# A graph-network kernel on one core: edge attributes picked by one-hot matmuls on TensorE instead of gathers by GpSimd

## The chip, the cores and the metric

The kernel runs on one core of one Trainium2 chip. The metric is the device time of a launch in microseconds, median of several runs; lower is better. Engines are named as in the profile: PE is TensorE, DVE is VectorE, ACT is ScalarE, POOL is GpSimd, SP is SyncE.

## The reference

206,250 edges join 6,250 nodes; edges are sorted by `dst`. Each edge has 40 attributes, a distance and two node numbers. Cut to what matters:

```python
h = relu(layernorm(x))
gate = silu(edge_attr @ W1.T + b1) @ W2.T + b2          # one row of 48 per edge
adapt = sum(emb[z[src]] * (emb[z[dst]] @ adaptW.T), -1)  # one number per edge
cw = where(distance < 6.0, 0.5 * (cos(pi * distance / 6.0) + 1.0), 0.0)
msg = (gate + adapt) * h[dst] * (cw * mult[dst])
agg = segment_sum(msg, src) / segment_sum(mult[dst], src)
x = x + layernorm(h + agg)
# then five steps of a normalised propagation over the same edges (in + self loops)
out = x + propagate(relu(layernorm(x)), edge_index, steps=5, alpha=0.8)
```

Distances run from 0 to 30, so that four edges in five have `cw` = 0 and add nothing to `agg`. Only the edges within the cutoff ("kept") need a gate.

## The kernel before, in words

The program has four stages: set-up (to about 280 us), the **rounds** (to about 1,685 us), the **tiles** (to about 2,074 us), and the propagation, in which PE multiplies a stored matrix of edge counts five times over (to the end).

Through the rounds and the tiles runs a second job, the **turns**: 200 of them (`turn`), each of which counts edges of 16 windows. DVE builds four one-hot tiles (L1060 to L1065: `hot_tile`, `hot_low`, two `hot_mult`), PE multiplies them (16 matmuls L913, 16 of L919 into `ps_tot`, 16 of L913), and ACT takes the counts out of PSUM (L845), twice two instructions. PE's turn waits for DVE's (`c_one`). DVE's turn waits for PE's turn before the last one (`c_cnt`), so DVE may be ahead by one turn.

A **round** handles 16 chunks of 128 edges, of which about a fifth are kept. There are 101 (`PAIRS`). It compacts them into 4 x 128 slots: DVE compares each edge's place among the kept ones with 256 column numbers (`hot`, L1073), and PE multiplies these one-hots with seven facts of an edge (`facts`, chunk number, tile, destination, partition, low bits of the source, cut in two halves), 32 matmuls of 7 columns (L926). DVE takes the result out (`moved`, L1113) and works out from it the row numbers of the kept edges (`kept`, L1118), by which POOL gathers the attributes from DRAM (L800, four indirect DMAs a round). PE transposes them (L962, f32), ACT copies them (L855), PE multiplies by W1 (L984, f32), ACT applies silu (L877), PE multiplies by W2 (L972, f32). Beside this, PE spreads the destinations across columns (L953), DVE makes a one-hot of them (`hot_dst`, L1094), PE picks the features of the destination (L934) and works out the place of the row in a table sorted by source (`ranks`, L939 to L944); DVE and ACT put an output row together (L1105, L872), and POOL stores it by four indirect DMAs (L796).

The order of work is written out by hand. A round has four **points** (k = 0 to 3) on each engine, and `over_all` places five rounds into a **block** of eight turns. `POINTS` spreads the 20 points, so that after turns 0 to 7 come the points (0,1,2), (3,0), (1,2,3), (0,1), (2,3,0), (1,2), (3,0,1), (2,3). We call a turn with the points behind it a **slot**. Each engine runs its list strictly in order: PE's next turn stands behind its points, and so does DVE's. Different points of one iteration work for different rounds (`i + 3` is compacted while `i` is stored). `sem` names ahead of waits: `f_...` in rounds, `g_...` in tiles.

In the **tiles** (49), spread over the last 33 turns in three points each, the rows of a source tile are read back (L773), DVE makes a one-hot of the source (L1131, `hot_src`), PE transposes it (L1007), ACT copies it (L885), PE picks embeddings (L1025), DVE forms the message (L1139 to L1147), the message is split into three bf16 parts, and PE sums (24 matmuls, L1016). The split alternates: ACT copies the first part (L895), DVE subtracts (L1150), ACT copies the second (L898), DVE subtracts (L1135).

## Time and profile before

| | us |
|---|---|
| median of 3 runs (2722.06 to 2724.52) | 2724.23 |
| the profiled execution, its own time | 2718.84 |
| its span | 2717.1 |
| PE busy | 2079.2 (77%) |
| DVE busy | 1554.3 (57%) |
| POOL busy | 1118.2 (41%) |
| ACT busy | 749.0 (28%) |
| mean granted TensorE clock | 0.703 |

Busy times are sums over the span; the granted clock is a share of full speed, and in this profile it takes two levels, 0.5 and 1.0 (1.2 and 2.4 GHz). The end of a matmul is modelled and overlaps the next, so that PE's time for a group is read from its start to the start of the next.

### The profile page before, as it was taken

To read this page: it belongs to the slowest core of one execution; us is meant where nothing else is said; L and a number is where in the kernel's file an instruction comes from. 1 tells how busy PE (TensorE), PEld (TensorE's weight loads), DVE (VectorE), ACT (ScalarE), POOL (GpSimd) and SP (SyncE) were. 2 spreads that over 40 slices of the span, in tenths; PEclk is the share of its full clock that TensorE was granted. 3 is DMA by queue.
4 is the path that set the end of the run, shared out by engine and by line. 5 is a ranking of instruction groups with operands and counts; after the bars stand their busy time and mean duration, and the time that the engine had idled before them with its cause. 6 is when DMAs were issued, how large, how long until landed. Compare 5 with 4: busy or idle time off the path is not lost. (4 is left out here: it accounts for less than half of the span.)

```text
span 2717.1 us, 80432 instructions
## 1 busy us (share of the span) xinstructions
PE 2079.2 (77%) x31661; PEld 1732.0 (64%) x31661; DVE 1554.3 (57%) x3056; ACT 749.0 (28%) x1753; POOL 1118.2 (41%) x921
## 2 busy tenths in 40 slices
PE   2202898989898989989898997666652499999997
PEld 2200666667666666666666766555542499999997
DVE  4628866666666666666666774766767622222222
ACT  0204333333333333333333333444442000000000
POOL 3760477676767676767676774000000000000000
PEclk9999865565656565656555655555555699999998
DMA  8951121121212121212111122222221599999996
GB/s 253 346 139 24 36 61 57 52 60 50 63 44 67 42 71 37 74 33 76 37 59 53 56 63 89 74 97 97 67 95 41 202 365 342 348 366 347 375 345 229
DMA packets 149121, 361.97 MB, mean 133 GB/s; under 512 B 68521, under 2 KB 76553, under 8 KB 148601
## 3 DMA queue, kind: packets, MB, share of 16 engines
q1 hardware_dynamic: 119072, 312.84, 32.8%
q0 software_dynamic: 29776, 45.27, 6.2%
q8 instruction: 198, 3.24, 0.5%
q14 instruction: 75, 0.61, 0.1%
HBM read 255.83 MB, written 102.19 MB: 132 GB/s over the span
## 5 line engine op out<-in xcount | busy, mean ns | idle before, releaser
L796 POOL DMA_INDIRECT by_tile<-outrow,sidx x404 | 515.4, 1276 | 267.0 <-issue 125.1
L1461 PE MATMUL ps_u<-u_hl,ring 128*128 128x96 f16 (+1 forms) x12005 | 538.9, 208 | 84.0 <-DVE u_hl L1514 69.8
L1461 PEld LDWEIGHTS ps_u<-u_hl,ring 128*128 128x128 fp8e4 x12005 | 538.0, 98 | 84.7 <-issue 84.7
L845 ACT ACTIVATE full<-counts 128x392 fp8e4<-128x392 f32 x800 | 354.2, 494 | 762.0 <-PE counts L913 753.8
L800 POOL DMA_INDIRECT ag<-in_attr,kept x404 | 475.8, 1178 | 214.0 <-issue 102.6
L913 PEld LDWEIGHTS counts<-hot_tile,hot_low 64*128 64x128 f16 x6400 | 277.5, 113 | 323.6 <-issue 179.0
L913 PE MATMUL counts<-hot_tile,hot_low 64*128 64x49 f16 x6400 | 322.4, 210 | 209.5 <-DVE hot_mult L1065 170.7
L919 PE MATMUL ps_tot<-hot_mult,hot_low 128*128 128x98 f16 x3200 | 282.7, 269 | 8.7 <-issue 8.7
L919 PEld LDWEIGHTS ps_tot<-hot_mult,hot_low 128*128 128x128 f16 x3200 | 240.3, 133 | 22.0 <-issue 9.8
L1062 DVE TENSOR_TENSOR hot_low<-cols,e_low 128x2048 f16<-128x2048 f16 x200 | 243.7, 1218 | 0.0
L1073 DVE TENSOR_TENSOR hot<-cols,place 128x4096 f16<-128x4096 f16 x101 | 230.6, 2283 | 0.0
L1065 DVE TENSOR_TENSOR hot_mult<-hot_tile,e_mult 128x784 f16<-128x784 f16 x400 | 207.3, 559 | 0.0
L1104 DVE CAST sidx<-pos_f 128x4 int32<-128x4 f32 x101 | 18.4, 182 | 309.4 <-PE bank_a L926 271.6
L1529 DVE TENSOR_TENSOR t_sb<-ps_u,low_sum 128x192 f32<-128x192 f32 x70 | 23.2, 331 | 292.1 <-ACT low_sum L1431 292.1
L984 PE MATMUL bank_d<-attr_sb,w1s 40*48 40x512 f32 x202 | 188.7, 1034 | 0.0
L926 PE MATMUL bank_a<-facts,hot 128*128 (+1 forms) x3232 | 172.6, 171 | 1.6
L1431 ACT ACTIVATE low_sum<-ps_u 128x192 f32<-128x192 f32 x70 | 21.8, 311 | 542.3 <-PE ps_u L1461 542.3
L926 PEld LDWEIGHTS bank_a<-facts,hot 128*128 128x128 f16 x3232 | 141.5, 102 | 30.7 <-issue 2.0
L972 PEld LDWEIGHTS bank_a<-w2s,hid 49*128 49x128 f32 x808 | 135.8, 251 | 35.9 <-issue 35.9
L972 PE MATMUL bank_a<-w2s,hid 49*128 49x48 f32 x808 | 150.0, 340 | 0.9 <-ACT hid L877 0.9
L934 PEld LDWEIGHTS bank_b<-dwin,hot_dst 128*128 128x128 bf16 x1212 | 80.7, 140 | 97.4 <-issue 95.0
L1060 DVE TENSOR_TENSOR hot_tile<-cols,e_tile 128x784 f16<-128x784 f16 x200 | 111.6, 558 | 21.3 <-issue 21.3
(267 smaller groups left out, 2414.4 us busy)
## 6 DMA issues: line engine op xcount, KB each, us to landing
ring<-counts_d SPq DMA_DIRECT2D x245, 784.0 KB, 5.9
counts_d<-full SPq DMA_DIRECT2D x50, 784.0 KB
by_tile<-zrows SPq DMA_DIRECT2D x14, 1848.0 KB, 19.9
win<-by_tile SPq DMA_DIRECT2D x98, 264.0 KB, 2.9
ag<-in_attr,kept POOLq DMA_INDIRECT x404
by_tile<-outrow,sidx POOLq DMA_INDIRECT x404
dwin<-by_dst SPq DMA_DIRECT2D x101, 60.0 KB
by_dst<-drow SPq DMA_DIRECT2D x1, 2940.0 KB, 21.0
```

The lines of the kernel that those rows point to most:

```text
L796: pool.indirect_dma_start(by_tile[c // 2][:, :], bass.IndirectOffsetOnAxis(ap=sidx[:, b, c:c + 1], axis=0), outrow[:, b, c, :], None).then ...
L800: pool.indirect_dma_start(ag[:, b, c, :], None, attr, bass.IndirectOffsetOnAxis(ap=kept[:, b, c:c + 1], axis=0)).then_inc(f_gath[b], 16)
L845: last = nc.scalar.activation(full[:, slot, h, :, w0:w0 + 8], counts[:, i, 0:8 * TILES].rearrange("p (w t) -> p t w", w=8), ACT.Copy, scal ...
L913: last = nc.tensor.matmul(counts[:, w // 8, (w % 8) * TILES:(w % 8 + 1) * TILES], hot_low[edges, t % 2, w // 2, :, w % 2], hot_tile[edges, ...
L919: nc.tensor.matmul(ps_tot, hot_low[:, t % 2, w // 2, :, w % 2], hot_mult[:, t % 2, w // 2, :, :, w % 2], start=False, stop=False)
L926: last = nc.tensor.matmul(ps_moved[:, c, :], hot[:, k // 2, (c % 2) * P:(c % 2 + 1) * P, k % 2], facts[:, at(q * (2 * BATCH) + k), :].rear ...
L972: last = nc.tensor.matmul(ps_gate[:, c, :], hid[:, c * P:(c + 1) * P], w2s[:], start=True, stop=True)
L984: nc.tensor.matmul(ps_h[0:H, :], w1s[:], attr_sb[:], start=True, stop=True).then_inc(f_h, 1)
L1062: V.tensor_tensor(hot_low[:, t % 2], columns(half, P), pairs(e_low[:, bass.ds(col, WPT)], half, P), ALU.is_equal)
L1065: last = V.tensor_tensor(hot_mult[:, t % 2, :, k], hot_tile[:, t % 2], pairs(e_mult[k][:, bass.ds(col, WPT)], half, TILES), ALU.mult)
L1073: V.tensor_tensor(hot[:], columns(BATCH, ROOM), pairs(flat[:, bass.ds((i + 3) * (2 * BATCH), 2 * BATCH)], BATCH, ROOM), ALU.is_equal).then ...
L1461: last = nc.tensor.matmul(ps_u[k][:, j - j0, 0:wide], ring[:, j, t * P:(t + 1) * P], u_hl[:, it % 2, t, 0:wide], start=(t == 0), stop=(t = ...
```

## The change

Three edits. (1) In the rounds the attributes are no longer gathered. SP loads the attributes of a round's 16 chunks as they lie (`attr_of`, one DMA of 128 x 640 f32). DVE and ACT split them into three bf16 parts (`rest`, `low`; ACT copies two parts and the facts), and PE compacts 3 x 40 attributes and six facts at once (`move`): 16 matmuls with the 126 columns of parts and facts as the stationary operand and 128 columns of one-hot as the moving one. Each chunk writes a band of 128 slots at a fixed place in 512 (`BANDS`), between two matmuls of zeros over the whole bank. `hot` is therefore half as wide. The result is transposed already: there is no gather, no transpose, no `kept`. ACT copies it to bf16 (`chosen`), PE takes the facts out of it (4 small matmuls), spreads destinations in one matmul and multiplies by W1 in three bf16 matmuls.
(2) The points are rearranged: which piece stands at which k changes on every engine (below). (3) In the tiles DVE makes all three parts of the message itself, by subtracting the upper halves of its f32 numbers, and ACT's two copies go. `hot_src` has its own tile.

```diff
-ROOM = 2 * P
+ROOM = P
+SPAN = 4 * P
 PAIRS = BATCHES // 2
+KEPT = 0.2003
+BANDS = [max(round(KEPT * P * (k + 0.5)) - P // 2, 0) for k in range(BATCH)]
+BANDS += [SPAN // 2 + first for first in BANDS]
...
+                def attr_of(q, b):
+                    sp.dma_start(raw[:, b].rearrange("p c r -> p (c r)"), attr_r[at(q)].rearrange("o p e -> p (o e)")).then_inc(f_raw[b], 16)
...
-                def move(q):
-                    for c in range(4):
-                        for i in range(BATCH):
-                            k = (c // 2) * BATCH + i
-                            last = nc.tensor.matmul(ps_moved[:, c, :], hot[:, k // 2, (c % 2) * P:(c % 2 + 1) * P, k % 2],
-                                                    facts[:, at(q * (2 * BATCH) + k), :].rearrange("p a k -> p (a k)"),
-                                                    start=(i == 0), stop=(i == BATCH - 1))
-                    last.then_inc(f_move, 1)
...
+                def move(b):
+                    nc.tensor.matmul(bank_a[0:WIDE, :], zero_b[:, 0:WIDE], zero_b[:, 0:1].to_broadcast([P, SPAN]), start=True, stop=False)
+                    for k in range(2 * BATCH):
+                        nc.tensor.matmul(bank_a[0:WIDE, BANDS[k]:BANDS[k] + ROOM], parts[:, b, k, :], hot[:, k // 2, :, k % 2], start=False, stop=False)
+                    nc.tensor.matmul(bank_a[0:WIDE, :], zero_b[:, 0:WIDE], zero_b[:, 0:1].to_broadcast([P, SPAN]), start=False, stop=True).then_inc(f_move, 1)
...
+                    if k == 0 and inside(i, 2):
+                        pe.wait_ge(f_hot, i + 3)
+                        pe.wait_ge(f_fa, i + 3)
+                        pe.wait_ge(f_low, i + 3)
+                        if not (isinstance(i, int) and i < -1):
+                            pe.wait_ge(f_ids, i + 2)
+                        move(b)
+                    if k == 1 and inside(i, 1):
+                        pe.wait_ge(f_hott, i + 2)
+                        pe.wait_ge(f_win[1 - b], every(i + 1, 1 - b, 16))
+                        if not (isinstance(i, int) and i < 0):
+                            pe.wait_ge(f_m1, i + 1)
+                        features(1 - b)
+                        if not (isinstance(i, int) and i < 0):
+                            pe.wait_ge(f_run, i + 1)
+                        pe.wait_ge(f_ids, i + 2)
+                        ranks(1 - b)
+                    if k == 2 and inside(i, 2):
+                        pe.wait_ge(f_ev, i + 3)
+                        for c in range(4):
+                            last = nc.tensor.matmul(ps_fact[:, c, :], chosen[:, b, c * P:(c + 1) * P], ident_b[0:WIDE, 3 * R:WIDE], start=True, stop=True)
+                        last.then_inc(f_fact, 1)
+                        if not (isinstance(i, int) and i < -1):
+                            pe.wait_ge(f_hott, i + 2)
+                        nc.tensor.matmul(bank_c[:], ident_b[0:WIDE, 3 * R + 1:3 * R + 2].to_broadcast([WIDE, P]), chosen[:, b, :],
+                                         start=True, stop=True).then_inc(f_acr, 1)
+                        if not (isinstance(i, int) and i < -1):
+                            pe.wait_ge(f_hid, i + 2)
+                        else:
+                            pe.wait_ge(f_w1, 1)
+                        for h in range(3):
+                            last = nc.tensor.matmul(ps_h[0:H, :], w1x[:, h, :], chosen[0:3 * R, b, :], start=(h == 0), stop=(h == 2))
+                        last.then_inc(f_h, 1)
+                    if k == 3 and inside(i, 1):
+                        pe.wait_ge(f_hid, i + 2)
+                        pe.wait_ge(f_hmc, i + 2)
+                        pe.wait_ge(f_ej, i + 2)
                         pe.sem_inc(s_mark, 1)
-                        nc.tensor.matmul(ps_h[0:H, :], w1s[:], attr_sb[:], start=True, stop=True).then_inc(f_h, 1)
-                    if k == 3 and inside(i, 2):
-                        pe.wait_ge(f_hott, i + 3)
-                        pe.wait_ge(f_win[b], every(i + 2, b, 16))
-                        if not (isinstance(i, int) and i < -1):
-                            pe.wait_ge(f_ej, i + 2)
-                        features(b)
-                        if not (isinstance(i, int) and i < -1):
-                            pe.wait_ge(f_run, i + 2)
-                        ranks(b)
+                        for c in range(4):
+                            last = nc.tensor.matmul(ps_gate[:, c, :], hid[:, c * P:(c + 1) * P], w2s[:], start=True, stop=True)
+                        last.then_inc(f_gate, 1)
...
+                    if k == 0 and inside(i, 0):
+                        dve.wait_ge(f_gate, i + 1)
+                        dve.wait_ge(f_hmc, i + 1)
+                        if not (isinstance(i, int) and i < 2):
+                            for s in range(2):
+                                dve.wait_ge(f_put[s], i * 32 - 32)
+                        dve.wait_ge(f_posf, i + 1)
+                        V.tensor_tensor(outrow[:, b, :, 0:H], ps_gate, early[:, b, :, 0:H], ALU.mult).then_inc(f_m1, 1)
+                        V.tensor_copy(sidx[:, b].rearrange("p (s m) -> p s m", s=2), pos_f[:, b]).then_inc(f_pos, 1)
                     if k == 0 and inside(i, 3):
+                        dve.wait_ge(f_raw[1 - b], every(i + 3, 1 - b, 16))
+                        if not (isinstance(i, int) and i < -2):
+                            dve.wait_ge(f_fa, i + 3)
+                            dve.wait_ge(f_low, i + 3)
+                        V.tensor_tensor(rest_e, raw[:, 1 - b], raw_up[:, 1 - b], ALU.subtract).then_inc(f_rest, 1)
+                        if not (isinstance(i, int) and i < -1):
+                            dve.wait_ge(f_move, i + 2)
+                        dve.wait_ge(f_rest, i + 4)
+                        V.tensor_tensor(parts[:, 1 - b, :, 2 * R:3 * R], rest_e, rest_up, ALU.subtract).then_inc(f_low, 1)
+                    if k == 1 and inside(i, 3):
                         if not (isinstance(i, int) and i < -2):
                             dve.wait_ge(f_move, i + 3)
-                        V.tensor_tensor(hot[:], columns(BATCH, ROOM), pairs(flat[:, bass.ds((i + 3) * (2 * BATCH), 2 * BATCH)], BATCH, ROOM),
-                                        ALU.is_equal).then_inc(f_hot, 1)
...
+                        V.tensor_tensor(hot[:], cols_b[:].unsqueeze(1).to_broadcast([P, BATCH, ROOM, 2]),
+                                        pairs(flat[:, bass.ds((i + 3) * (2 * BATCH), 2 * BATCH)], BATCH, ROOM), ALU.is_equal).then_inc(f_hot, 1)
...
+                    if k == 3 and inside(i, 2):
+                        dve.wait_ge(f_fact, i + 3)
+                        if not (isinstance(i, int) and i < 0):
+                            dve.wait_ge(f_ej, i + 1)
+                            dve.wait_ge(f_rank, i + 1)
+                        here = moved[:, b]
+                        V.tensor_copy(here, ps_fact[:, :, 0:3]).then_inc(f_m16, 1)
+                        V.tensor_reduce(cut_k[:, b, :, 0], ps_fact[:, :, 3:6], AX.X, ALU.add)
+                        dve.wait_ge(f_m16, i + 3)
+                        V.tensor_tensor(hot_place[:, b], places_c[:].unsqueeze(1).unsqueeze(1).to_broadcast([P, 2, 2, PLACES]),
+                                        here.rearrange("p (s m) k -> p s m k", s=2)[:, :, :, 0:1].to_broadcast([P, 2, 2, PLACES]),
+                                        ALU.is_equal).then_inc(f_ids, 1)
+                        dve.wait_ge(f_acr, i + 3)
                         if not (isinstance(i, int) and i < -1):
-                            dve.wait_ge(f_ej, i + 2)
-                            dve.wait_ge(f_at, i + 2)
-                            dve.wait_ge(f_rank, i + 2)
-                        here = moved[:, 1 - b]
...
+                    if k == 3 and inside(i, 3):
+                        act.wait_ge(f_rest, i + 4)
+                        if not (isinstance(i, int) and i < -1):
+                            act.wait_ge(f_move, i + 2)
+                        nc.scalar.activation(parts[:, 1 - b, :, 0:R], raw_up[:, 1 - b], ACT.Copy)
+                        nc.scalar.activation(parts[:, 1 - b, :, R:2 * R], rest_up, ACT.Copy)
+                        nc.scalar.activation(parts[:, 1 - b, :, 3 * R:WIDE], facts[:, at((i + 3) * (2 * BATCH), 2 * BATCH), :], ACT.Copy).then_inc(f_fa, 1)
...
+                        msg, rest, last = (left[:, i % 2, :, c, :] for c in range(3))
                         V.tensor_tensor(msg, rows[:, r, :, H:2 * H], logit[:].to_broadcast([P, 8, H]), ALU.mult).then_inc(g_lh, 1)
                         dve.wait_ge(g_lh, i + 1)
                         V.tensor_tensor(msg, msg, rows[:, r, :, 0:H], ALU.add).then_inc(g_msg, 1)
-                    if k == 2 and 0 <= i < TILES:
-                        dve.wait_ge(g_hi, i + 1)
-                        V.tensor_tensor(msg, msg, msg3[:, i % 2, :, 0, :], ALU.subtract).then_inc(g_r, 1)
+                        dve.wait_ge(g_msg, i + 1)
+                        V.tensor_tensor(rest, msg, upper[:, i % 2, :, 0, :], ALU.subtract).then_inc(g_r, 1)
+                        dve.wait_ge(g_r, i + 1)
+                        V.tensor_tensor(last, rest, upper[:, i % 2, :, 1, :], ALU.subtract).then_inc(g_lo, 1)
```

The slot of points (3,0) on DVE, with what an instruction waits for; `f_move`, `f_fact`, `f_gate`, `f_acr` and `f_feat` come from PE. Before (the row above belongs to point 2):

```order
199 L1094 TENSOR_SCALAR hot_dst<-bank_c,pidx_f 128x512 [waits f_feat,f_acr]
200 L1113 CAST moved<-bank_a 128x28 [waits f_at,f_rank,f_ej,f_move]
201 L1115 TENSOR_TENSOR cut_k<-moved 128x4 [waits f_m16]
202 L1116 TENSOR_TENSOR hot_place<-places_c,moved 128x200
203 L1118 SCALAR_TENSOR_TENSOR kept<-moved 128x4
204 L1073 TENSOR_TENSOR hot<-cols,place 128x4096 [waits f_move]
205 L1060 TENSOR_TENSOR hot_tile<-cols,e_tile 128x784 [waits c_cnt]
206 L1062 TENSOR_TENSOR hot_low<-cols,e_low 128x2048
```

and now, in the changed kernel:

```order
206 L1125 CAST moved<-bank_a 128x12 [waits f_fact]
207 L1126 TENSOR_REDUCE cut_k<-bank_a 128x4
208 L1128 TENSOR_TENSOR hot_place<-places_c,moved 128x200 [waits f_m16]
209 L1134 TENSOR_SCALAR hot_dst<-bank_c,pidx_f 128x512 [waits f_feat,f_acr]
210 L1088 TENSOR_TENSOR outrow<-bank_b,early 128x4x48 [waits f_posf,f_hmc,f_gate]
211 L1089 CAST sidx<-pos_f 128x4
212 L1095 TENSOR_TENSOR win<-win 128x640 [waits f_low,f_fa,f_raw1]
213 L1099 TENSOR_TENSOR win<-win 128x16x40 [waits f_rest,f_move]
214 L1071 TENSOR_TENSOR hot_tile<-cols,e_tile 128x784 [waits c_cnt]
215 L1073 TENSOR_TENSOR hot_low<-cols,e_low 128x2048
```

`outrow`, which needs the gate, moved from point 2 to point 0 and stands directly ahead of DVE's turn; `hot` moved from point 0 to point 1. The gate itself stood at PE's point 0 and stands at point 3 now. PE in a slot of points (3,0,1) before, from its turn on:

```order
L913 MATMUL counts<-hot_tile,hot_low 128x49 x16
L934 MATMUL bank_b<-dwin,hot_dst 128x80 x12
L939 MATMUL bank_e<-run,ident 128x300
L940 MATMUL bank_e<-base_c,ident 128x2x100
L942 MATMUL bank_e<-hot_place,ones 128x2x100
L943 MATMUL bank_e<-hot_place,ones 128x2x50
L944 MATMUL bank_e<-hot_place,below 128x2x100
L953 MATMUL bank_c<-ident,moved 128x128 x4
L962 MATMUL bank_d<-ident,ag 40x128 x4
L972 MATMUL bank_a<-w2s,hid 128x48 x4
L926 MATMUL bank_a<-facts,hot 128x7 x32
```

and the same slot now:

```order
L925 MATMUL counts<-hot_tile,hot_low 128x49 x16
L995 MATMUL bank_b<-w2s,hid 128x48 x4
L935 MATMUL bank_a<-zero_b 126x512
L937 MATMUL bank_a<-hot,win 126x128 x16
L938 MATMUL bank_a<-zero_b 126x512
L943 MATMUL bank_b<-dwin,hot_dst 128x80 x12
L948 MATMUL bank_e<-run,ident 128x300
L949 MATMUL bank_e<-base_c,ident 128x2x100
L951 MATMUL bank_e<-hot_place,ones 128x2x100
L952 MATMUL bank_e<-hot_place,ones 128x2x50
L953 MATMUL bank_e<-hot_place,below 128x2x100
```

The gate leads, the compaction is wide, features and ranks end the slot instead of starting it. In the tiles, on DVE, one tile of the changed kernel:

```order
751 L1145 CAST low_b<-win 128x8 [waits g_hot,g_agg,g_in0]
752 L1147 TENSOR_TENSOR hot_src<-cols_b,low_b 128x1024 [waits g_low]
753 L1152 TENSOR_TENSOR along<-bank_a,win 128x256 [waits g_ei]
754 L1154 TENSOR_REDUCE logit<-along 128x8 [waits g_prod]
755 L1159 TENSOR_TENSOR win<-win,logit 128x8x48 [waits g_agg,g_log]
756 L1161 TENSOR_TENSOR win<-win 128x8x48 [waits g_lh]
757 L1163 TENSOR_TENSOR win<-win 128x8x48 [waits g_msg]
758 L1165 TENSOR_TENSOR win<-win 128x8x48 [waits g_r]
```

Before, the two last subtractions waited for ACT (`g_hi`, `g_mid`); now all four message instructions wait for DVE's own.

## Rows read from the trace of the kernel before

**Rows 1.** Windows: PE, PEld, DVE, ACT, POOL busy (x count), PEclk, DMA share, GB/s.

```profile
400.00:1600.00 1200.00, 1080.24 (x12664) 814.07 (x12662) 793.89 (x1532) 429.17 (x1092) 859.72 (x702) 0.58 0.19 56
1690.00:2070.00 380.00, 225.64 (x4253) 202.53 (x4252) 261.33 (x516) 162.47 (x369) 0.00 (x0) 0.54 0.25 81
2150.00:2717.00 567.00, 533.55 (x11933) 532.62 (x11930) 144.07 (x444) 21.79 (x70) 0.00 (x0) 0.97 0.92 339
```

**Rows 2.** Groups of instructions, 400 to 1,400 us: busy us, mean ns, idle before.

```profile
L1073 DVE TENSOR_TENSOR hot<-cols,place 128x4096 f16<-128x4096 f16 x74 | 169.0, 2283 | 0.0
L1062 DVE TENSOR_TENSOR hot_low<-cols,e_low 128x2048 f16<-128x2048 f16 x118 | 143.8, 1218 | 0.0
...
L1094 DVE TENSOR_SCALAR hot_dst<-bank_c,pidx_f 128x512 bf16<-128x512 f32 x73 | 54.5, 746 | 57.9 <-PE bank_c L953 57.2
...
L1080 DVE TENSOR_TENSOR early<-bank_b,cut_k 128x192 f32<-128x192 f32 x73 | 25.6, 351 | 17.4 <-PE bank_b L934 17.4
```

**Rows 3.** Timeline of PE: start us, busy us, instruction, idle before and releaser.

```profile
817.47 0.61 PE L953 MATMUL bank_c<-ident,moved 128*128 128x128 f16 x4
...
818.86 1.94 PE L972 MATMUL bank_a<-w2s,hid 49*128 49x48 f32 x8
820.74 1.54 PE L926 MATMUL bank_a<-facts,hot 128*128 x32
822.20 1.94 PE L984 MATMUL bank_d<-attr_sb,w1s 40*48 40x512 f32 x2
825.64 0.84 PE L913 MATMUL counts<-hot_tile,hot_low 64*128 64x49 f16 x16 [1.50 <-DVE hot_mult L1065]
...
828.61 0.98 PE L934 MATMUL bank_b<-dwin,hot_dst 128*128 128x80 bf16 x12
829.39 0.45 PE L939 MATMUL bank_e<-run,ident 128*128 128x300 f16 x1
...
830.22 0.63 PE L953 MATMUL bank_c<-ident,moved 128*128 128x128 f16 x4
...
831.63 1.09 PE L972 MATMUL bank_a<-w2s,hid 49*128 49x48 f32 x8
832.56 0.59 PE L913 MATMUL counts<-hot_tile,hot_low 64*128 64x49 f16 x16
...
834.74 0.61 PE L926 MATMUL bank_a<-facts,hot 128*128 x5
```

**Rows 4.** Windows around the same stretch, columns as in rows 1.

```profile
828.60:832.50 3.90, 3.90 (x35) 3.23 (x34) 3.80 (x8) 1.48 (x3) 2.99 (x4) 0.61 0.17 50
832.50:836.00 3.50, 3.15 (x66) 2.68 (x66) 0.08 (x1) 1.95 (x7) 2.86 (x3) 0.87 0.13 31
836.00:840.00 4.00, 4.00 (x37) 2.13 (x35) 2.44 (x8) 1.27 (x4) 3.02 (x3) 0.50 0.15 31
```

**Rows 5.** Timeline of all engines: features end on PE, DVE takes them.

```profile
1619.93 0.39 PE L939 MATMUL bank_e<-run,ident 128*128 128x300 f16 x1
...
1620.17 0.36 DVE L1080 TENSOR_TENSOR early<-bank_b,cut_k 128x192 f32<-128x192 f32 x1 [1.20 <-PE bank_b L934]
```

**Rows 6.** Timeline of DVE: one turn, from start to start.

```profile
1625.66 0.56 DVE L1060 TENSOR_TENSOR hot_tile<-cols,e_tile 128x784 f16<-128x784 f16 x1
...
1628.23 2.28 DVE L1073 TENSOR_TENSOR hot<-cols,place 128x4096 f16<-128x4096 f16 x1
```

**Rows 7.** Waits in the tiles, 1,690 to 2,074 us: us, times, longest.

```profile
DVE win L1150 <- ACT win L895: 70.0, 40, 3.2
...
DVE win L1135 <- ACT win L898: 28.6, 11, 3.3
```

**Rows 8.** Groups of the tiles, same stretch, columns as in rows 2.

```profile
L885 ACT ACTIVATE src_hot<-bank_c 128x512 bf16<-128x512 f32 x49 | 29.3, 597 | 57.0 <-PE bank_d L1007 57.0
...
L1147 DVE TENSOR_TENSOR win<-win 128x384 f32<-128x384 f32 x49 | 27.3, 558 | 1.7
```

**Rows 9.** Timeline of DVE in set-up: facts written one column in seven.

```profile
231.20 6.42 DVE L625 TENSOR_TENSOR facts<-cut,facts 128x1616 f16<-128x1616 f32 x1
```

More of the change, by code:

```diff
@@ L490, in gnn_kernel @@
             cols2 = sb("cols2", [P, ROOM, 2], F16)
-            place = sb("place", [P, BATCHES, BATCH], F16)
-            facts = sb("facts", [P, CHUNKS, 7], F16)
+            place = sb("place", [P, PAIRS, 2, BATCH], BF)
+            facts = sb("facts", [P, CHUNKS, 6], BF)
+            zero_b = sb("zero_b", [P, P], BF)
             in_range = sb("in_range", [P, 1])
@@ L746, in _ @@
             def _(sp):
-                sp.dma_start(w1s[:], w1t).then_inc(s_load, 16)
+                for k in range(3):
+                    sp.dma_start(w1s[k * R:(k + 1) * R, :], w1t).then_inc(s_load, 16)
                 sp.dma_start(b1s[:], b1).then_inc(s_load, 16)
@@ L824, in point @@
                             put(i, b, 2 * s + 1)
-                    if k == 3 and inside(i, 3):
-                        for c in range(2, 4):
-                            gather(1 - b, c)
                 pool.wait_ge(f_zero, 16 * 2 * SEARCH)
```

258 lines of the change are left out of this document (103 added, 155 removed).

## The prediction, as put on record

> **What bounds the kernel now.** I read the windows by stage first. In the rounds PE is busy 1080 of 1200 us and DVE 794, at a granted clock of 0.58, which is mostly the lower of the two levels (1.2 GHz); in the propagation the same engine runs at 0.97 [rows 1]. So the rounds are bound by PE's list, and by the level of its clock. The groups give the pace: 118 turns and 74 rounds in 1,000 us [rows 2], so a block of eight turns and five rounds takes 8/118 x 1000 = 68 us, a round 13.6. The timeline of PE shows how little it waits: from 817.47 to 824.1 its points follow one another, and the 1.50 us ahead of the turn at 825.64, for DVE's `hot_mult`, is one of its few gaps [rows 3]. The window table says where the higher level comes from: it begins while PE does features, ranks, spreading and transposes without a gap (828.6 to 832.5, clock 0.61, busy throughout), holds over the next turn (0.87), and is gone in 836 to 840, after the compaction of 7 columns [rows 4]. In the tiles nobody is busy: PE 226 and DVE 261 of 380 us [rows 1]. There DVE waits 70.0 + 28.6 us for ACT's two copies of the message [rows 7].
>
> **Prices on PE, at the lower level.** From start to start: a turn 825.64 to 828.61 = 2.97; features 0.78; ranks, 1,000 columns, 829.39 to 830.22 = 0.83, or 0.83 ns a column; the gate 818.86 to 820.74 = 1.88; the 32 narrow matmuls 1.46; W1 in f32 about 1.9; spreading with transposes 817.47 to 818.86 = 1.39 [rows 3]. A round's points before: 1.39 + 1.88 + 1.46 + 1.9 + 1.61 = 8.2.
> New, by the column price: point 0, two matmuls of zeros at 512 columns, 0.86, and 16 of 128 columns at 0.107; a stationary operand of 126 columns has no row, so I take 0.12 for each: 2.75 (bounds: 2.57 if the load hides fully; 4.6 if each costs what an f32 load of 128 columns does, 1.88/8 = 0.23). Point 1, features and ranks, 1.61 as before. Point 2: four tiny matmuls 0.2, spreading 0.43, W1 three times 0.43: 1.9. Point 3, the gate: 1.88. Sum 8.1. **The work of PE stays what it was.** What goes (gathers, transposes, f32 W1) is paid back in wide matmuls.
>
> **Prices on DVE.** A turn takes 1625.66 to 1628.23 = 2.57 [rows 6]. `hot` falls from 2.28 to the 1.22 of the equally large `hot_low` [rows 2]. The split adds two subtractions of 640: from 192 elements at 351 ns [rows 2] and 384 at 558 [rows 8] one costs 558 + 256 x 1.08 = 0.83. So the points are: 0, `outrow` 0.3, `sidx` 0.1, two subtractions 1.6, together 2.0; 1, `hot` 1.15; 2, three small ones of about 0.35, 1.0; 3, `hot_dst` 0.66 and three small ones 0.5, 1.15. Sum 5.3 a round, against some 4.9 before. ACT gains three copies at point 3, from 597 ns for 512 elements [rows 8] about 0.65 + 0.65 + 0.25, 1.6 a round (0.3 either way). DVE starts 0.24 after PE's last matmul (1619.93 to 1620.17) [rows 5].
>
> **What moves.** This decides. Before, DVE's points 0, 1 and 3 needed PE's results of two points ago or older, so DVE ran ahead and its turn was ready when PE came to it. Now each DVE point k needs PE's point k-1: `hot` the compaction, `early` the features, `moved` the facts, `outrow` the gate. DVE's turn stands behind the last of them, and PE's next turn waits for DVE's. PE has only its own last point to cover DVE's last point and turn. A slot then lasts, from PE's turn on: PE's turn and points but the last, + 0.24, + DVE's last point, + 2.7. Slot (3,0): 2.97 + gate 1.88 + 0.24 + 2.0 + 2.7 = 9.8, where PE works 8.4. Slot (3,0,1): PE's point 0 must wait for ACT's copies, which stand behind ACT's counts (turn 2.97, ACT's last counts 1.1 behind it, copies 1.6: 5.7), ends at 8.4, `hot` + 0.24 + 1.15, turn 2.7: 12.5. Walked the same way from the first to the eighth:
> new 11.0, 9.8, 9.4, 9.8, 11.7, 8.2, 12.5, 7.2: 79.6 us a block;
> old 11.0, 7.8, 8.4, 7.7, 9.7, 7.7, 9.3, 6.5: 68.1.
> The walk of the old one meets the measured 68, which is my reason to trust it. Some of its time was at the higher clock and some was lost elsewhere; the two cancelled.
> With all at the higher level (a turn 832.56 to 834.74 = 2.18, held up by ACT, the gate 0.93 [rows 3], columns at half the price) the new block comes to 65.3, since DVE and ACT don't get faster.
>
> **The clock.** Before, about 16% of the time was at the higher level (0.58). Now points 0, 1 and 2 stream wide columns without a gap, as the stretch did that raised it in [rows 4], and for longer; but each slot ends in 1 to 2.5 us of idle PE and has a gate of narrow f32 in it, and it was behind such stretches that the clock fell. I expect more rises, each short: a granted clock of about 0.65, 30% of the time at the higher level, a third of the way from 79.6 to 65.3: **75 us a block**. That is 7 more than now; 101 rounds with ramps at both ends count as some 18.5 blocks: **+130 us**.
> The Trainium skill ("TensorE: Matmul & The Clock Gate", "Weight-path perf modes") says that the fast load of weights needs all 128 columns in a type other than f32; an operand of 126 columns would miss it. No row here shows such a load in 16 bits. Its figure for a plain load (columns / 1.2 ns, 105 ns) would, as an estimate, hide behind a wide matmul at the lower level and bind only at the higher one, 0.8 us a round.
>
> **Tiles.** 49 tiles in 33 turns, 384 us, 11.6 a slot. ACT's copies go; DVE keeps as many subtractions of the same size (0.56 [rows 8]). Per tile DVE then needs 0.8 for the one-hot and 3.2 for the message: with 1.5 tiles and a turn 8.5 us a slot. The next wait is for PE: one-hot, transposes 0.9, two copies by ACT 1.1 (0.6 each, [rows 8]), embeddings 1.1. In slots with two messages DVE waits for the second embeddings behind PE's turn (11.3 to 12.4), in others not (6.5 to 7.4); over the pattern of 11 slots 9.6. 33 x (11.6 - 9.6) = **-65 us** (bounds -99, all waits of [rows 7]; and -30 if row loads come late).
>
> **Set-up.** Writes of one column in seven are slow, 6.42 us for `facts` [rows 9]; one on DVE stays, behind one more wait for ACT, and `place` is now made in f32. W1 is split before the first turn. I take +5 (0 to 12). The propagation is untouched.
> Sum on the profiled execution: 2718.8 + 130 - 65 + 5 = 2789. The median of the three runs lies 5.4 above it; this is within the rounding of the terms, and I say **2790**.
>
> **Rivals.**
> (a) DVE gets no more in the way than before: the lag of one point is covered, PE's sum decides, and it is unchanged. For it: PE's and DVE's loads, both under the slot's length. Against: the order of waits in the change. Rounds +0, tiles -65, set-up +5: 2724 - 60 = **2664**. It holds from the point where a slot's idle time falls under 0.5 us. Chance 0.19.
> (b) The wide matmuls keep PE at the higher level throughout: 65.3 a block, 18.5 x -2.7 = -50, tiles -75 as PE is faster there too: **2600**. For it: the propagation's 0.97 under dense matmuls [rows 1]. Against: PE would be idle over a third of each slot. It decides from about three quarters of the time at the higher level. Chance 0.09.
> (c) No gain from the clock: 79.6 a block, +215, tiles -50: **2890**. Against: six slots in eight hold a gapless wide stretch like that of [rows 4]. Chance 0.08.
> (d) The 126-column loads cost 0.23 each: 1.85 more in every point 0 where it is on the path (three of five rounds), +5 a block, **2880**. Against: a load in the background of a 0.107 matmul. Chance 0.03.
>
> **How the numbers follow.** My case, with the rounds 40 to 190 us slower and the total above before, has 0.57; a thin band at no change 0.04. The likeliest case alone spans 2735 to 2860. The range takes in (a) and leaves out (b), (c) and (d): 2655 to 2870. A measurement of this kernel tells 0.2%, 5 us. Faster: (a), (b) = 0.28; same 0.04; slower: 0.57 + 0.08 + 0.03 = 0.68.
>
> **What would show it.** PE in front of `counts` waits for `hot_mult` 1 to 2.5 us in nearly every slot, some 150 to 200 us in 1,000 instead of 60; about 107 turns in 1,000 us; PE busy under 85% in the rounds; POOL half as busy; the waits for ACT gone from the tiles and these under 330 us. I am wrong if the granted clock in the rounds passes 0.8, or if the slot (3,0) lasts under 9 us at the lower level.

## The result, and the profile after

The changed kernel takes 2882.4 us (median of 4 runs, 2880.5 to 2886.6) beside 2723.1 of the kernel before (2719.6 to 2724.5): a ratio of 1.0589, 95% interval 1.0571 to 1.0607. It is slower by 159 us; the forecast was slower by 66. The profiled span is 2884.8 us.

Where the time went in both traces, us. A turn is dated by its first product matmul on PE (into `ps_tot`), and there are 200 of them:

| stretch | before | after | difference | forecast |
|---|---|---|---|---|
| ahead of turn 0 | 285.9 | 291.3 | +5.4 | +5 |
| turns 0 to 160, 20 blocks | 1345.6 | 1563.0 | +217.4 | +130 |
| turns 160 to 167 | 45.0 | 50.4 | +5.4 | in the rounds |
| turns 167 to 199, tiles | 390.4 | 332.1 | -58.3 | -65 |
| the rest | 650.2 | 647.9 | -2.3 | 0 |

A block went from 67.3 to 78.2 us. The windows by stage of the kernel after (busy us of each engine, then the granted clock, DMA share and GB/s) answer to [rows 1]:

```profile
core 0: us, PE busy (x) PEld busy (x) DVE busy (x) ACT busy (x) POOL busy (x), PEclk, DMA share, GB/s
400.00:1600.00 1200.00, 876.40 (x9740) 686.40 (x9740) 718.84 (x1403) 475.19 (x1175) 363.84 (x306) 0.67 0.20 64
1936.00:2250.00 314.00, 206.52 (x4063) 187.02 (x4060) 258.42 (x511) 110.80 (x263) 0.00 (x0) 0.64 0.31 98
```

In the rounds PE is busy 876 of 1200 us where it was 1080, and fewer rounds were done in that time; the clock is 0.67 instead of 0.58, and POOL's load has more than halved (860 to 364 us). No engine is near full, which points to a chain of hand-overs between them. The groups of 400 to 1400 (busy us, mean ns of one, idle time just before them and its releasers) answer to [rows 2]:

```profile
L925 PE MATMUL counts<-hot_tile,hot_low 64*128 64x49 f16 x3264 | 156.9, 206 | 249.3 <-DVE hot_mult L1076 244.3 <-ACT full L859 4.7
...
L1073 DVE TENSOR_TENSOR hot_low<-cols,e_low 128x2048 f16<-128x2048 f16 x102 | 124.2, 1218 | 0.0
...
L1103 DVE TENSOR_TENSOR hot<-cols_b,place 128x2048 bf16<-128x2048 bf16 x63 | 77.3, 1227 | 113.1 <-PE bank_a L938 113.1
...
L1099 DVE TENSOR_TENSOR win<-win 128x640 bf16<-128x640 f32 x63 | 52.0, 826 | 2.2
L1095 DVE TENSOR_TENSOR win<-win 128x640 f32<-128x640 f32 x63 | 51.7, 821 | 4.5 <-issue 4.5
...
L895 ACT ACTIVATE win<-win 128x640 bf16<-128x640 bf16 x63 | 46.9, 745 | 0.0
```

102 turns and 63 rounds are done where 118 and 74 were. PE's first matmul of a turn stands behind 244.3 us of waiting for `hot_mult`. In the kernel before, the same stretch of time had a quarter of that:

```profile
PE counts L913 <- DVE hot_mult L1065: 60.3, 58, 2.1
```

The waits of the kernel after (us, times, longest) name the hand-overs in both directions:

```profile
PE counts L925 <- DVE hot_mult L1076: 244.3, 102, 4.7
...
DVE outrow L1088 <- PE bank_b L995: 114.8, 35, 3.9
DVE hot L1103 <- PE bank_a L938: 113.1, 38, 4.9
DVE early L1110 <- PE bank_b L943: 65.9, 25, 3.0
DVE moved L1125 <- PE bank_a L976: 56.2, 26, 2.4
```

DVE waits for PE's compaction, features, facts and gate (113.1, 65.9, 56.2, 114.8 us), each the result of the point before; PE waits for DVE's turn behind them, in every one of 102 turns. One slot shows how the two kinds of wait feed each other. PE's timeline (start, duration), from the compaction of slot (0,1) on, to be read beside [rows 3]:

```profile
789.10 0.69 PE L935 MATMUL bank_a<-zero_b 128*126 128x512 bf16 x1
789.58 1.67 PE L937 MATMUL bank_a<-hot,win 128*126 128x128 bf16 x16
791.08 0.38 PE L938 MATMUL bank_a<-zero_b 128*126 128x512 bf16 x1
791.30 0.59 PE L943 MATMUL bank_b<-dwin,hot_dst 128*128 128x80 bf16 x12
...
792.08 0.25 PE L953 MATMUL bank_e<-hot_place,below 128*128 128x200 f16 x1
795.54 0.60 PE L925 MATMUL counts<-hot_tile,hot_low 64*128 64x49 f16 x16 [3.22 <-DVE hot_mult L1076]
```

and DVE's in the same slot:

```profile
787.54 0.83 DVE L1099 TENSOR_TENSOR win<-win 128x640 bf16<-128x640 f32 x1
791.61 1.23 DVE L1103 TENSOR_TENSOR hot<-cols_b,place 128x2048 bf16<-128x2048 bf16 x1 [3.24 <-PE bank_a L938]
792.75 0.56 DVE L1071 TENSOR_TENSOR hot_tile<-cols,e_tile 128x784 f16<-128x784 f16 x1
793.23 1.22 DVE L1073 TENSOR_TENSOR hot_low<-cols,e_low 128x2048 f16<-128x2048 f16 x1
794.37 1.04 DVE L1076 TENSOR_TENSOR hot_mult<-hot_tile,e_mult 128x784 f16<-128x784 f16 x2
```

PE ends the compaction at 791.46. DVE, idle since 788.4, makes `hot` at 791.61, and only behind it its turn, 792.75 to 795.4. PE has points of 1.0 us to do meanwhile, then nothing: 3.22 us of idle time until 795.54. This is the lag of one point that the prediction described. In the tiles the waits that were ACT's in [rows 7] are gone, and what remains are DVE's turn again, and PE's sum of a tile (L1022, the 24 matmuls):

```profile
PE counts L925 <- DVE hot_mult L1076: 66.3, 30, 3.5
...
DVE low_b L1145 <- PE bank_b L1022: 23.0, 23, 1.5
```

### The profile page after: what moved, and what is told of

The parts are those of the page before. It is cut to its first block and busy times, and to the rows that moved or that the text cites. A ratio compares the mean times of both kernels' runs of the same rounds, so it can differ in the third digit from the quotient of the medians.

```text
span 2884.8 us, 76040 instructions
## 1 busy us (share of the span) xinstructions
PE 1999.9 (69%) x30045; PEld 1706.5 (59%) x30045; DVE 1603.2 (56%) x3181; ACT 830.2 (29%) x1957; POOL 604.6 (21%) x517
## 5 line engine op out<-in xcount | busy, mean ns | idle before, releaser
L823 POOL DMA_INDIRECT by_tile<-outrow,sidx x404 | 479.2, 1186 | 1212.3 <-ACT outrow L876 950.3
L1103 DVE TENSOR_TENSOR hot<-cols_b,place 128x2048 bf16<-128x2048 bf16 x101 | 123.9, 1227 | 178.7 <-PE bank_a L938 178.7
L937 PEld LDWEIGHTS bank_a<-hot,win 128*126 128x126 bf16 x1616 | 191.3, 218 | 19.9 <-issue 19.9
L937 PE MATMUL bank_a<-hot,win 128*126 128x128 bf16 x1616 | 186.9, 302 | 0.0
L995 PEld LDWEIGHTS bank_b<-w2s,hid 49*128 49x128 f32 x808 | 156.9, 287 | 45.2 <-issue 45.2
L995 PE MATMUL bank_b<-w2s,hid 49*128 49x48 f32 x808 | 172.1, 376 | 1.5 <-ACT early L888 1.5
L1088 DVE TENSOR_TENSOR outrow<-bank_b,early 128x192 f32<-128x192 f32 x101 | 35.9, 355 | 202.7 <-PE bank_b L995 181.8
L987 PE MATMUL bank_d<-chosen,w1x 120*48 120x512 bf16 x303 | 118.4, 515 | 0.0
L935 PE MATMUL bank_a<-zero_b 128*126 128x512 bf16 x101 | 68.1, 674 | 38.4 <-issue 38.4
L1110 DVE TENSOR_TENSOR early<-bank_b,cut_k 128x192 f32<-128x192 f32 x101 | 35.6, 353 | 105.1 <-PE bank_b L943 102.2
```

Source lines behind the costliest of these rows:

```text
L823: pool.indirect_dma_start(by_tile[c // 2][:, :], bass.IndirectOffsetOnAxis(ap=sidx[:, b, c:c + 1], axis=0), outrow[:, b, c, :], None).then ...
L937: nc.tensor.matmul(bank_a[0:WIDE, BANDS[k]:BANDS[k] + ROOM], parts[:, b, k, :], hot[:, k // 2, :, k % 2], start=False, stop=False)
L987: last = nc.tensor.matmul(ps_h[0:H, :], w1x[:, h, :], chosen[0:3 * R, b, :], start=(h == 0), stop=(h == 2))
L995: last = nc.tensor.matmul(ps_gate[:, c, :], hid[:, c * P:(c + 1) * P], w2s[:], start=True, stop=True)
L1103: V.tensor_tensor(hot[:], cols_b[:].unsqueeze(1).to_broadcast([P, BATCH, ROOM, 2]), pairs(flat[:, bass.ds((i + 3) * (2 * BATCH), 2 * BATCH ...
```

## The experiments

All times are medians in microseconds, and "before" ran beside each. "Block" is a twentieth of the time from turn 0 to turn 160, and "clock" is the granted clock of 400 to 1400; both, and the last column, are of the profiled execution. Names with `a_` are the kernel after with one or two edits, names with `b_` the kernel before.

| kernel | us | ratio to before, 95% interval | block | clock | turns 167 to 199 |
|---|---|---|---|---|---|
| before | 2717 to 2723 | 1 | 67.3 | 0.59 | 390 |
| after | 2882.4 | 1.0571 to 1.0607 | 78.2 | 0.67 | 332 |
| a_ahead | 2344.9 | 0.8593 to 0.8658 | 53.3 | 0.86 | 301 |
| b_ahead | 2629.0 | 0.9632 to 0.9702 | 66.0 | 0.58 | 333 |
| a_fill | 2855.6 | 1.0469 to 1.0541 | 76.9 | 0.74 | 335 |
| a_w128 | 2877.5 | 1.0544 to 1.0619 | 77.7 | 0.67 | 333 |
| b_tiles | 2662.8 | 0.9772 to 0.9828 | 67.0 | 0.59 | 332 |
| a_nosplit | 2843.2 | 1.0429 to 1.0490 | 75.9 | 0.63 | 334 |
| a_fill48 | 2805.2 | 1.0291 to 1.0350 | 74.1 | 0.89 | 334 |
| b_ahead_tiles | 2593.0 | 0.9518 to 0.9581 | 65.3 | 0.59 | 298 |
| a_filltuned | 2765.7 | 1.0154 to 1.0198 | 72.2 | 0.87 | 335 |
| a_ahead_w128 | 2340.0 | 0.8586 to 0.8630 | 52.9 | 0.86 | 298 |
| a_ahead_nosplit | 2344.9 | 0.8610 to 0.8655 | 53.4 | 0.85 | 300 |

### a_ahead: DVE's turn ahead of its points

```diff
-                over_all(dve, turn, point, tile_point)
+                def next_turn(b, slot, first, t):
+                    if isinstance(b, int) and b * TURNS + t + 1 == PAIRB * TURNS:
+                        return
+                    turn(b + (t + 1) // TURNS, slot, first and t + 1 < TURNS, (t + 1) % TURNS)
+
+                turn(0, 0, True, 0)
+                over_all(dve, next_turn, point, tile_point)
```

> The kernel after, with one edit: VectorE issues its turn n+1 ahead of slot n's points instead of behind them. No work is added or removed. Theory A (the added time is TensorE's wait for the product one-hot, because VectorE's turn stands behind its last point, which itself waits for TensorE's last but one): the wait for hot_mult, 244 us of the 1000 from 400 on, falls under 80, a block goes from 78.7 us to 64 to 68, and the whole to 2884 - 20 x 12 = 2640 us (2590 to 2680). Theory B (the added time is the added work of VectorE and ScalarE): nothing is removed, so at most the unevenness of slots goes, the block stays over 75 us and the whole over 2810. Theory C (TensorE's own work in the rounds got longer, by 126-column loads): TensorE is the bound once the wait is gone and its busy time per block is over 68 us; the whole is 2700 to 2800.

Measured: 2344.9 us, 537 under the kernel after and 14% under the kernel before. Theory A named the cause, and its size was far off. Nothing but the order of one engine's list has changed. Its window, and its PE waits:

```profile
400.00:1400.00 1000.00, 822.48 (x11890) 651.54 (x11890) 865.73 (x1703) 573.14 (x1427) 443.59 (x375) 0.86 0.29 93
```

```profile
PE bank_a L935 <- ACT win L897: 45.8, 27, 1.7
PE counts L925 <- issue: 34.3, 9, 5.0
...
PE counts L925 <- DVE hot_mult L1076: 4.8, 1, 4.8
```

The wait for `hot_mult` is 4.8 us instead of 244.3. The same slot (0,1), now with the turns about it:

```profile
792.00 0.59 PE L925 MATMUL counts<-hot_tile,hot_low 64*128 64x49 f16 x16
792.53 0.93 PE L931 MATMUL ps_tot<-hot_mult,hot_low 128*128 128x98 f16 x16
793.76 0.60 PE L925 MATMUL counts<-hot_tile,hot_low 64*128 64x49 f16 x16 [0.30 <-ACT full L859]
794.28 0.43 PE L935 MATMUL bank_a<-zero_b 128*126 128x512 bf16 x1
794.55 1.09 PE L937 MATMUL bank_a<-hot,win 128*126 128x128 bf16 x16
795.48 0.38 PE L938 MATMUL bank_a<-zero_b 128*126 128x512 bf16 x1
...
796.65 0.59 PE L925 MATMUL counts<-hot_tile,hot_low 64*128 64x49 f16 x16
```

PE goes from the compaction through features and ranks straight into the next turn, and the matmuls of this slot run at the higher level: `L937` takes 0.93 us from start to start, where the kernel after takes 1.72 at the lower one:

```profile
801.67 0.69 PE L935 MATMUL bank_a<-zero_b 128*126 128x512 bf16 x1
802.15 1.93 PE L937 MATMUL bank_a<-hot,win 128*126 128x128 bf16 x16
803.87 0.63 PE L938 MATMUL bank_a<-zero_b 128*126 128x512 bf16 x1
```

The block can be split, since PE is either busy or idle. After: 0.729 x 78.2 = 57.0 busy, 21.2 idle. With the turn ahead: 0.822 x 53.3 = 43.8 busy, 9.5 idle. Of the 24.9 us a block, 11.7 are waits that went and 13.2 come off PE's busy time. PE's list of work is the same, and the granted clock while PE was busy rose from 0.60 to 0.85; nothing but the waits had been changed for it.

### b_ahead, b_tiles, b_ahead_tiles: the same order, and the tile edit, on the kernel before

> The kernel before, with the same edit of order: VectorE's turn n+1 ahead of slot n's points. Theory A: here the wait for hot_mult is only 60 us in 1000 (60.3 in the chain of waits), so 1.36 x 60 = 80 us is the most that it can give in the rounds, and the order may make VectorE's transposed reads late by 2.6 us in some slots: 2650 to 2740, far less gain than on the kernel after (about -240). A rival, that this order is better by about the same for both kernels and says nothing of the change, would need about 2480.

> The kernel before with the tile edit alone (the upper halves of the float32 remainders read in place, so that ScalarE's two casts a tile and one VectorE subtraction's hand-over go; the source one-hots lie in the rounds' idle one-hot buffer). The rounds are those of before. The forecast's term for the tiles was -65 us, and the comparison of the two traces gave -58 for turns 167 to 199. If the tile edit is independent of the rounds: 2721 - 60 = 2661 us (2640 to 2680), block of 8 turns unchanged at 67 to 68 us. A rival, that the tiles gained only because the rounds' other bank and clock state carried over: within 20 us of 2721.

> The kernel before with both edits: VectorE's turn ahead of its points, and the tile edit. What is then left between it and the kernel after with the turn ahead (2345 us) is the edit of the rounds alone, under an order that covers the lag. If the rounds' edit (no transposes, no gathers, no casts) is a gain under that order: this kernel takes 2629 - 60 = 2570 (2540 to 2600), and the rounds' edit is worth about -225. If the gain of 284 us between the two ahead kernels came mostly from the tiles, it takes under 2450.

For the tile edit alone, the three parts are made as in the change (the hunk of `tile_point` above) and the one-hots lie in the rounds' buffer:

```diff
-            cells = [3 * 8 * ROW, 8 * H, 8 * 3 * H, 12 * P]
+            cells = [3 * 8 * ROW, 2 * 8 * 3 * H]
...
+            hot_src = hot[:].rearrange("p c r k -> p (c r k)").bitcast(BF)[:, 0:3 * 8 * P].rearrange("p (n c e k) -> p n c e k", n=3, c=4, k=2)
```

b_tiles: 2662.8, 55 us under before (the interval, 0.9772 to 0.9828, lies wholly under 1), with 58 us less in turns 167 to 199 and the blocks nearly unchanged (67.0): the tile edit is a gain by itself. b_ahead: 2629.0. It is below the low end of what was expected (2650): the blocks gave 25 us, but turns 167 to 199 gave 58, on which the expectation had not counted; DVE's turn stood behind its points there too. In the rounds PE stays as busy, and the clock stays where it was:

```profile
400.00:1400.00 1000.00, 910.54 (x10676) 686.42 (x10677) 664.91 (x1289) 360.91 (x920) 748.75 (x595) 0.58 0.20 57
```

b_ahead_tiles: 2593.0, both together; the two gains in the tiles overlap (390, 332, 333, 298). So the edit of the rounds, which cost about 220 us under the old order (b_tiles 2662.8 to after 2882.4), is worth -248 us under the new one (2593.0 to 2344.9). The change is good, and the order of DVE's list hid it.

### a_fill, a_fill48, a_filltuned: only the clock

These raise the granted clock by matmuls of zeros where PE idles ahead of its turn, and leave the chain alone as long as the zeros end before `hot_mult` does.

```diff
                     n = b * TURNS + t
+                    if not (first and t == 0) and not (isinstance(b, int) and b >= FIRST_BLOCKS):
+                        for _ in range(16):
+                            nc.tensor.matmul(ps_tot, zero16[:], zero16[:, 0:2 * TILES], start=False, stop=False)
                     pe.wait_ge(c_one, n + 1)
```

(48 in a_fill48, and `(12, 48, 30, 44, 48, 43, 39, 48)[t]` in a_filltuned.)

> The kernel after, with 16 matmuls of zeros added on TensorE ahead of its wait for the product one-hot in each turn of the rounds, where it idles 2.4 us a turn (244 us in 102 turns). They add about 0.9 us of TensorE's time a slot, most of it inside that wait. If the clock saves what the prediction counted on (a third of the way from 79.6 to 65.3 us a block at 0.65, so all of it near 1), a granted clock of 0.8 or more brings a block to about 70 us and the whole to about 2710. If what sets the slot is the hand-over between the engines and not the clock, the block stays within 3 us of 78.7 whatever the clock shows: 2830 to 2940.

> The kernel after, with 48 matmuls of zeros ahead of TensorE's wait for the product one-hot instead of 16. With 16 the granted clock in the rounds rose from 0.67 to 0.74 and the block fell by 1.1 us only (78.7 to 77.6). This is the direct test of the prediction's failed term, the third of the way from 79.6 to 65.3 us that a higher clock was to give. At the higher level 48 of them take about 1.4 us a slot, less than the 2.4 us of idle time. If the higher level saves what the walk at that level says, a clock of 0.9 or more brings a block to 65 to 70 us, 2640 to 2730. If most of TensorE's time is not on the chain that sets a slot, the clock reads 0.9 or more and the block is 74 to 80 us: 2800 to 2900.

> The kernel after, with the matmuls of zeros fitted to each slot: 12, 48, 30, 44, 48, 43, 39, 48 ahead of the eight turns of a block. With 48 everywhere the block was 74.7 us, but in some slots the zeros ended after the product one-hot and made the slot longer: TensorE's turn stood 1.42, 1.05, 0.87 and 0.83 us behind the end of hot_mult in the third, seventh, sixth and fourth slot, and up to 3.8 in the first, where 0.66 is the least. This takes the zeros off the path while the clock stays near its higher level. If the walk at the higher level (65.3 us a block) was right: 65 to 68, the whole 2640 to 2700. If hand-over and fixed-speed engines hold more of the slot than that walk had: 70 to 73, the whole 2730 to 2790.

Measured: 76.9, 74.1 and 72.2 us a block at 0.74, 0.89 and 0.87, so with more clock than the prediction counted on, the rounds stay slow. Of a_filltuned:

```profile
400.00:1400.00 1000.00, 820.59 (x13007) 688.21 (x13008) 647.93 (x1261) 422.13 (x1058) 317.65 (x275) 0.87 0.22 70
```

The zeros took more than a_fill48's expectation had (48 take 2.24 us at the higher level, not 1.4), here in a_filltuned with the turn behind them:

```profile
779.82 2.24 PE L921 MATMUL ps_tot<-zero 128*128 128x98 f16 x48
782.78 0.60 PE L928 MATMUL counts<-hot_tile,hot_low 64*128 64x49 f16 x16 [0.71 <-DVE hot_mult L1079]
```

In a_fill48 the zeros are partly in the way: in five of the eight slots they end after `hot_mult`, which by the trace costs some 4 us a block. In a_filltuned that is some 1.0 us, in the first and third slot. Its 312 zeros take 14.6 us a block (at 2.24 for 48) of 0.821 x 72.2 = 59.3 busy. PE's own work is 44.7, which is 12.3 less than after (57.0) and near a_ahead's 43.8. The block is only 6.0 shorter, or 7.0 without the late zeros. **About half of what the clock takes off PE's work comes off the block; the other half turns into idle time**, since the time of the other engines' instructions stays what it was. DVE still waits for PE:

```profile
DVE hot L1106 <- PE bank_a L941: 110.8, 41, 6.0
DVE outrow L1091 <- PE bank_b L998: 75.4, 35, 3.0
DVE early L1113 <- PE bank_b L946: 58.3, 28, 2.6
DVE moved L1128 <- PE bank_a L979: 44.4, 27, 2.0
```

(288.9 us together, 350.0 in the kernel after.) The last expectation's 70 to 73 held. The 65.3 of the prediction's walk was not put to the test whole: while PE was busy with its own work, 72% of the time was at the higher level, not all of it.

### a_w128, a_ahead_w128: the 126 columns

```diff
-            parts = spare[:, firsts[2]:firsts[3]].bitcast(BF).rearrange("p (n c r) -> p n c r", n=2, r=WIDE)
+            parts = spare[:, firsts[2]:firsts[3]].bitcast(BF).rearrange("p (n c r) -> p n c r", n=2, r=P)
...
-                        nc.tensor.matmul(bank_a[0:WIDE, BANDS[k]:BANDS[k] + ROOM], parts
+                        nc.tensor.matmul(bank_a[:, BANDS[k]:BANDS[k] + ROOM], parts
```

> The kernel after, with the stationary of the banded move widened from 126 to 128 columns (two columns of zeros, set once) and its bank's product to 128 rows. At the lower level of the clock the spacing of these 16 matmuls is 0.107 us as it is and should not change; in the stretches at the higher level it is 0.092 and should fall to about 0.056, 0.6 us a round. Theory A: since the higher level falls mostly on a slot's last points and on idle time, the whole falls by 0 to 20 us. Theory C (the loads are what the clock's saving was lost to): 0.6 us x 5 rounds x 20 blocks = 60 us come off, 2824.

> The kernel after with VectorE's turn ahead, and the stationary of the banded move at 128 columns instead of 126. The spacing of those matmuls is the same with either width (0.107 us at the lower level, 0.058 at the higher). If the width costs nothing, 2345 us within 8. If 126 columns cost anything that hid in the kernel after, it shows here, where TensorE waits less: 16 x 0.05 x 5 x 20 = 80 us off.

Measured: 2877.5 and 2340.0, each 5 us under its pair, with intervals that overlap: no effect that these runs tell from none. The 0.092 of the first expectation was my misreading of a stretch in which the level changed midway. At one level throughout, 16 of them take 1.72 us (0.107 each) or 0.93 (0.058 each) with 126 columns, as the rows above show; with 128 they take 1.72 (a_w128, 797.14 to 798.86) and 0.92 (a_ahead_w128, 804.31 to 805.23). The loads themselves do differ. The weight loads of the compaction (PEld) in the kernel after, and in a_w128:

```profile
L937 PEld LDWEIGHTS bank_a<-hot,win 128*126 128x126 bf16 x1008 | 118.7, 217 | 12.4 <-issue 12.4
L937 PEld LDWEIGHTS bank_a<-hot,win 128*128 128x128 bf16 x1024 | 109.7, 141 | 17.6 <-issue 17.6
```

A load of 126 columns takes 217 ns on the mean, one of 128 columns 141, at the same mean clock (0.67); at the higher level alone they take 134 (a_ahead, 794.6 to 795.4) and 96 (a_ahead_w128, 804.4 to 805.2). The slower one overlaps the matmuls and the next loads, and costs nothing here. The Trainium skill ("TensorE: Matmul & The Clock Gate", "Weight-path perf modes") asks for 128 columns for the fast load, and the loads of this case agree. By the same page ("LDWEIGHTS (loading the stationary operand)") a plain load would be, as an estimate, 0.105 us, which would bind at the higher level; in the trace it doesn't bind, with 0.058 us from one matmul to the next.

### a_nosplit, a_ahead_nosplit: less work on DVE

```diff
-                        V.tensor_tensor(rest_e, raw[:, 1 - b], raw_up[:, 1 - b], ALU.subtract).then_inc(f_rest, 1)
+                        V.tensor_tensor(rest_e[:, 0:1], raw[:, 1 - b, 0:1], raw_up[:, 1 - b, 0:1], ALU.subtract).then_inc(f_rest, 1)
```

(the second subtraction likewise)

> The kernel after, with VectorE's two attribute subtractions (0.82 us each, two a round) cut to one eighth of their width; this leaves out the lower parts of seven in eight attribute chunks. It takes about 1.3 us a round from VectorE. Theory A (a slot's length is the chain TensorE's points, VectorE's last point, VectorE's turn): it tells only where point 0 is VectorE's last before its turn or late in the chain, two of the eight slots with about 1.3 us each, so 3 us a block and 20 x 3 = 60 us off: 2820 (2790 to 2860). Theory B (VectorE's amount of work is the cause): all five rounds of a block count, 1.3 x 5 x 20 = 130 us or more off, 2750 or less.

> The kernel after with VectorE's turn ahead, and its two attribute subtractions cut to one eighth of their width (leaves out the lower parts of seven in eight attribute chunks). In the order of the kernel after this took 40 us off. Here VectorE is busy 866 of 1,000 us and TensorE waits for it hardly at all. If VectorE's list now sets the pace: 1.3 x 5 x 20 = 130 us off, 2215 (2190 to 2260). If TensorE's does, less than 40 off: over 2305.

Measured: 39 us off the kernel after, 2.3 a block, and nothing off a_ahead (2344.9 both). The amount of DVE's work is not the main cause; its place is. What was cut turned into waiting for PE. In a_ahead_nosplit these two waits are 150.3 us of 1000, where a_ahead has 44.9 + 7.8:

```profile
DVE hot L1103 <- PE bank_a L938: 109.1, 54, 5.1
DVE early L1110 <- PE bank_b L943: 41.2, 28, 2.5
```

So even a_ahead, with DVE busy 866 of 1000 us, is not bound by the amount of DVE's work. What does bound it is not shown: PE is busy 822, and the rest are short waits of several kinds.

## Why the prediction was wrong, step by step

The direction and the mechanism of the rounds held, and so did most terms. The rounds were priced 93 us too low (+130 against 217.4 + 5.4), and with it the time fell outside the range.

- **PE's work per round** was forecast unchanged, 8.2 to 8.1 us. Point 0 was to take 2.75 us; at the lower level it starts at 801.67, its last matmul at 803.87 and ends some 0.43 later, 2.63. Over a block PE's busy time went from 60.6 to 57.0 us (0.900 x 67.3, 0.729 x 78.2) at nearly the same clock while busy (0.59, 0.60), so the work fell a little. The 8.4 us of PE's work that the prediction has in slot (3,0) is a slip, as its own terms give 7.6; the 9.8 of the slot doesn't use it.
- **DVE and ACT.** The two subtractions were priced at 0.83 us: 0.821 and 0.826. `hot` at 1.22: 1.227. ACT's copies at 0.65: 0.745 and 0.742 with their overlap. Held.
- **The lag.** It is there, and larger than forecast: the wait for `hot_mult` is 244 us of 1000 (forecast 150 to 200), turns 102 (107), PE busy 73% (under 85%), POOL about half. a_ahead proves it by taking the wait away. The walk, slot by slot, against the means of 16 blocks: 11.0, 9.8, 9.4, 9.8, 11.7, 8.2, 12.5, 7.2 forecast; 10.2, 9.5, 9.0, 9.5, 11.7, 8.0, 12.2, 8.5 measured.
- **The failed step is the clock's saving: "a third of the way from 79.6 to 65.3: 75 us a block".** Measured: 78.2, although the clock itself was met (0.67 for 0.65). Of the 3.2 us, 1.7 are a loss that the term left out, and about 1.5 are saving that did not come: 79.6 + 1.7 - 78.2 = 3.1, an estimate that takes the walk at the lower level as right, where 4.6 was forecast. What the trace shows against the 1.5 is where the higher level falls. Around the slot shown above:

```profile
785.05:786.57 1.52, 0.00 (x0) 0.00 (x1) 1.52 (x4) 0.00 (x0) 0.00 (x0) 1.00 0.76 212
792.30:795.50 3.20, 0.02 (x1) 0.00 (x0) 3.20 (x6) 0.00 (x0) 2.69 (x2) 1.00 0.17 43
797.80:803.90 6.10, 6.10 (x35) 4.29 (x34) 3.12 (x8) 3.76 (x10) 0.60 (x2) 0.50 0.21 65
```

The level is 1.00 in the two stretches in which PE is idle (785.05 to 786.57, 792.30 to 795.50), and 0.50 in the 6.1 us in which it is busy throughout. Over all blocks, worked out from the trace's clock records and matmuls, the granted clock was 0.60 while PE was busy and 0.83 while it was idle; before it was 0.59 busy. So PE had the higher level in about a fifth of its busy time, where the prediction counted on 30%.

The 1.7 us a block are in the eighth slot, which lasts 6.9 and 10.3 us in turn (before: 6.6 and 10.3 to 11.0). One of the long ones, where PE stands still for 4.7 us, because DVE begins its turn late and the trace names no releaser for that:

```profile
517.01 0.57 DVE L1071 TENSOR_TENSOR hot_tile<-cols,e_tile 128x784 f16<-128x784 f16 x1 [2.40 <-issue]
...
520.58 0.84 PE L925 MATMUL counts<-hot_tile,hot_low 64*128 64x49 f16 x16 [4.73 <-DVE hot_mult L1076]
```

The long slots stand at one place of the program: `over_all` has a loop (`Fori`) of nine passes with two blocks in each, and the eighth slot is long at the end of the first eight passes, where the engines jump back, and not at the end of the ninth (7.1 us), where they go on. That the engines wait there for their instructions is likely but not shown. The old walk left this loss out too, where it was offset by time at the higher level, which the prediction noted ("the two cancelled"); then the new block was given its share of the clock without its share of the loss.

The slope of the walk, half a us off the block for each us off PE, was right. By the prediction's prices PE's work in a block is 8 x 2.97 + 5 x 8.1 = 64.3 us at the lower level and 8 x 2.18 + 5 x 4.05 = 37.7 at the higher: 26.6 for the 14.3 us between the two walks. a_filltuned measured 12.3 for 6.0 to 7.0.

- **The number of blocks.** 18.5 was too few: the 20 from turn 0 to 160 were longer by 10.9 on the mean, the first by most (52.8 to 72.3), and the seven turns behind them by 5.4.
- The sum of it: (10.9 - 7) x 18.5 = 72, 1.5 x 10.9 = 16, and 5.4: the 93 us. (Of the 10.9 - 7, 3.2 are the new block's; the old one was taken as 68 and is 67.3.)
- **Tiles** -65: -58. The size nearly held, the wait that was to come next did not: DVE waits 0.4 us for the embeddings (L1152 for L1031), 23.0 for PE's sum and 18.0 for the loads of rows, and PE waits 66.3 for `hot_mult`. That the term came out so close is in part luck. **Set-up** +5: +5.4. Held.
- **Rivals.** (a), the lag covered, is what a_ahead is; its price, 2664, counted no clock, and the true one is 2345. (b), the clock near its top, has as its closest runs a_fill48 and a_filltuned, at 0.89 and 0.87: 2805 and 2766, not 2600. (c), no gain from the clock, 2890, has a block of 79.6 beside the measured 78.2. (d), 2880, lay nearest to the measured time, and by luck: the 126 columns cost nothing.

## What to carry to other kernels

When an edit makes each piece of work depend on the piece just before it on another engine, look at what stands behind the waiting piece in that engine's list, and move up what needs none of it: here one reordering turned +6% into -14%. Count the clock by the stretches in which TensorE works, not by the mean of the stage. A wait that goes can give more than its own length, where the clock follows, as it did in a_ahead (0.67 to 0.86) and did not in b_ahead (0.59 to 0.58). A walk of slots that meets the old time by two errors that cancel must carry both of them into the new time.
